# Query projection by seven half-width products in an attention kernel on one core

### What is the reference?

```python
qkv = jnp.einsum('bnc,cd->bnd', xf, W_qkv)
qkv = qkv.reshape(B, -1, h, 3 * C)
q, k, v = jnp.split(qkv, 3, axis=-1)
atten = jnp.einsum('bihd,bjhd->bijh', q, k) * scale
atten = jax.nn.softmax(atten, axis=2)
res = jnp.einsum('bijh,bjhd->bihd', atten, v)
res = res.reshape(B, -1, h * C)
res = jnp.einsum('bnd,dc->bnc', res, W_out) + b_out
res = res + xf
```

### What was edited?

From the fifth group of queries on (g = 5 to 63), the queries too are made by seven products of 2 x 2 blocks, each of three matmuls of 256 columns: 21 in all. Their left operands are the blocks of A and four sums of them, kept in the new `a_c`; their right operands are blocks and sums of the turned image that the score products already use. Products 1, 2, 6, 5, 7 and 4 are in the unit u = 0, spread over three places in it, product 3 between the first two quarters of the weighing in the unit u = 1. ScalarE copies out three times 256 columns, and VectorE joins four blocks from PSUM. The high part moves from GpSimd to ScalarE, in two pieces of 3 and 4 blocks, and the low part on VectorE is cut the same way, the second piece in the next unit. At the start, GpSimd forms the four sums of each head's A, and ScalarE and VectorE split them in the third and fourth pair; `m_w` takes the space of `wo`, and the maxima of images 4 to 7 are all taken through one buffer, later. The scale of A is 2^12 instead of 2^14. The diff, cut to its core:

```diff
@@ tensor
+            def q_product(k, half, name):
+                bank, o, left, (t, n, c) = {
+                    "1": (0, 0, (a_w, 0), (0, 0, 0)), "2": (0, 1, (a_w, 2), (0, 0, 1)),
+                    "6": (0, 0, (a_c, AS2), (1, 0, 1)), "5": (1, 0, (a_c, AS1), (1, 0, 0)),
+                    "7": (0, 0, (a_c, AS3), (1, 1, 0)), "4": (1, 1, (a_w, 3), (1, 1, 1)),
+                    "3": (1, 0, (a_c, AS4), (0, 1, 1))}[name]
+                head = (k % HEADS) * (CT * C)
+                par = ((k // HEADS) % 2) * (4 * 4 * BANK)
+                for l, r in parts():
+                    rhs = x_turn[:].rearrange("p a n c q -> p (a n c q)")[
+                        :, bass.ds(par + ((((2 * t + r) * 2 + n) * 2 + c) * BANK + half * 2 * P), 2 * P)]
+                    mm = pe.matmul(ps[:, Q_BANK + bank, o * 2 * P:(o + 1) * 2 * P],
+                                   left[0][:, bass.ds(head + (l * ASIZE + left[1] * P), P)], rhs, ...)
+                mm.then_inc(qp_made, 1)
...
+                sevens = not (first_image and k < 2) and not (last and half)
...
-                    pe.wait_ge(q_split, f + 1)
+                    pe.wait_ge(qs_split, 2 * (f - 1) + 1)
...
-                if u == 0 and later:
+                if u == 0 and sevens:
+                    weigh_tiles(k - 1, half, (4, 5, 6), 0)
...
+                    pe.wait_ge(added, GT * (f - 2) - 1)
+                    q_product(k + half, 1 - half, "1")
+                    q_product(k + half, 1 - half, "2")
+                elif u == 0 and later:
...
                     for t in (0, 1):
                         weigh(k_of, 1 - half, t, 0)
+                        if t == 0 and sevens:
+                            pe.wait_ge(q_joined, 4 * seven(g) + SUM["21"])
+                            q_product(k + half, 1 - half, "3")
...
+                elif u == 0:
+                    pe.wait_ge(qs_split, 2 * (f - 1) + 2)
                 score_product(k, half, u, "6", U_BANK, S2, (1, 0, 1), False)
...
+                if u == 0 and sevens:
+                    weigh_tiles(k - 1, half, (7,), 0).then_inc(y_made, 1)
+                    weigh_tiles(k - 1, half, (4, 5, 6), 1)
...
+                elif u == 0 and sevens:
+                    pe.wait_ge(q_joined, 4 * seven(g) + SUM["11"])
+                    q_product(k + half, 1 - half, "6")
+                    pe.wait_ge(added, 1 + GT * (f - 2))
+                    q_product(k + half, 1 - half, "5")
+                    weigh_tiles(k - 1, half, (7,), 1).then_inc(y_made, 1)
+                    pe.wait_ge(qu_copied, 3 * seven(g) + COPY["u2"])
+                    q_product(k + half, 1 - half, "7")
+                    q_product(k + half, 1 - half, "4")
...
@@ scalar
+            def q_part(g, par, i):
+                s7 = g - FIRST_SEVEN
+                first, end = ((0, 3), (3, 7))[i]
+                if i == 0:
+                    act.wait_ge(q_joined, 4 * s7 + SUM["12"])
+                else:
+                    act.wait_ge(q_summed, 4 * g)
+                act.activation(q_t[:, par, 0, first:end]..., q_s[:, first + 1:end + 1, :]..., ACT.Copy)
+            def q_run(g, name):
+                s7 = g - FIRST_SEVEN
+                act.wait_ge(qp_made, 7 * s7 + {"u1": PRODUCT["2"], "u2": PRODUCT["6"], "u3": PRODUCT["7"]}[name])
+                if name == "u1":
+                    act.wait_ge(qs_split, 2 * (g - 1))
+                act.activation(q_s[:, Q_COPY[name], :], ps[:, Q_BANK, 0:2 * P], ACT.Copy, scale=Q_DOWN)
...
                     exps(n - 1, 1 - half if u == 0 else half, 1 - u, 1)
+                if u == 0 and sevens:
+                    q_run(f + 1, "u1")
                 copy(m, "u2", "6", 1, "12")
...
                     y_part(f - 2, 0)
+                if u == 1 and sevens:
+                    q_part(f + 1, 1 - half, 0)
                 copy(m, "u3", "7", 2, "21")
+                if u == 0 and sevens:
+                    q_run(f + 1, "u2")
+                    q_run(f + 1, "u3")
+                if u == 1 and sevens:
+                    q_part(f + 1, 1 - half, 1)
...
                 exps(n, half, u, 0)
-                if u == 0 and not (last and half) and later:
-                    q_copy(f + 1, 0, Q_BANK)
-                    q_copy(f + 1, 1, Q_BANK + 1)
+                if u == 0 and sevens:
+                    y_part(f - 2, 1)
@@ vector
+            def q_join(g, name):
...
+                dve.scalar_tensor_tensor(out=q_s[:, out_, :], in0=ps[:, Q_BANK + bank, o * 2 * P:(o + 1) * 2 * P],
+                                         scalar=Q_DOWN, in1=q_s[:, run, :], op0=ALU.mult, op1=ALU.add)
+            def q_low(g, par, i, plain):
+                first, end = ((0, 3), (3, 7))[i]
...
                     finish_unit(n - 1, 1 - half if u == 0 else half)
+                    if u == 0:
+                        q_low(f, half, 1, first_image and f < FIRST_SEVEN)
                     probs_part(n - 1, 0)
+                    if u == 1 and sevens:
+                        q_join(f + 1, "12")
+                        y_part(f - 2, 1)
...
+                if u == 0 and sevens:
+                    q_join(f + 1, "11")
...
-                    q_part(f + 1, 1 - half)
+                    q_low(f + 1, 1 - half, 0, not sevens)
...
                 bias_of(n, half, 0, "21")
-                if u == 0 and later:
+                if u == 0 and sevens:
+                    q_join(f + 1, "22")
+                    q_join(f + 1, "21")
+                elif u == 0 and later:
                     y_part(f - 2, 1)
@@ gpsimd
+            def c_sums(h, base):
+                a11, a21, a12, a22 = (a_raw[h][:, b * P:(b + 1) * P] for b in range(4))
+                s2, s3, s4, s1 = (a_sums[h][:, b * P:(b + 1) * P] for b in range(4))
+                pool.tensor_tensor(s1, a21, a22, ALU.add).then_inc(c_summed, 1)
...
-                pool.wait_ge(q_summed, base + 4)
-                pool.sem_inc(pool_begun, 1)
-                pool.tensor_copy(q_t[:, par, 0]..., q_s[:, 1:8, :]...).then_inc(q_high, 1)
+                if not sevens:
+                    pool.wait_ge(q_summed, base + 4)
+                    pool.sem_inc(pool_begun, 1)
+                    pool.tensor_copy(q_t[:, par, 0]..., q_s[:, 1:8, :]...).then_inc(q_high, 1)
```

More of the change, by code:

```diff
@@ L27 @@
 TOP = 2.0 ** 14
+A_TOP = 2.0 ** 12
 X_TOP = 2.0 ** 12
@@ L36 @@
 A11, A22, A12, S1, S2, S3, S4 = range(7)
+FIRST_SEVEN = 5
+AS2, AS3, AS4, AS1 = range(4)
 PRODUCT = {"1": 1, "2": 2, "6": 3, "5": 4, "7": 5, "4": 6, "3": 7}
 COPY = {"u1": 1, "u2": 2, "u3": 3}
+Q_COPY = {"u1": 0, "u2": 1, "u3": 2}
 SUM = {"11": 1, "22": 2, "21": 3, "12": 4}
@@ L122, in attention, with late_quarter @@
         stage_flat = stage[:].rearrange("p b q -> p (b q)")
-        a_raw = [None, stage_flat[:, 0:BANK], stage_flat[:, BANK:2 * BANK], wqk[:, 1, HEADS - 1, :]]
-        seen = {4: wo[:].rearrange("p s c -> p (s c)"), 5: m_raw}
-        seen[6], seen[7] = seen[4], seen[5]
+        def late_quarter(i):
+            return x_nat[:, 4 + i].rearrange("p l b q -> p (l b q)").bitcast(F32)
+        a_raw = [late_quarter(3), a_spare[:], stage_flat[:, BANK:2 * BANK], wqk[:, 1, HEADS - 1, :]]
+        a_sums = [a_raw[0], a_raw[1], late_quarter(2), a_raw[3]]
+        m_w = wo[:].rearrange("p s c -> p (s c)").bitcast(F16)
+        seen = {b: m_raw for b in range(SLOTS, B)}
         def image(slot):
@@ L285, in load, with see_next @@
                              x_dram[bass.ds(b, 1)].rearrange("b p t c -> p (b t) c")).then_inc(x_loaded, 16)
-            def see_next(b, first_half):
-                sp.wait_ge(maxima_taken, first_half)
+            def see_next(b):
+                if b == SLOTS:
+                    sp.wait_ge(m_split, HEADS)
+                else:
+                    sp.wait_ge(maxima_taken, 2 * (b - 2))
                 sp.sem_inc(sp_begun, 1)
@@ L297, in turn_pair @@
                     sp.wait_ge(a_made, HEADS)
+                turn_unit(2 * k, 0, 0, early)
+                if first and k == 2:
+                    see_next(5)
                 if first and k == 3:
-                    see_next(7, 8)
-                turn_unit(2 * k, 0, 0, early)
+                    see_next(7)
                 turn_unit(2 * k, 0, 1, early)
@@ L309, in turn_pair @@
                     sp.wait_ge(m_made, HEADS)
+                turn_unit(2 * k + 1, 1, 0, early)
+                if first and k == 1:
+                    see_next(4)
                 if first and k == 2:
-                    see_next(6, 6)
-                turn_unit(2 * k + 1, 1, 0, early)
+                    see_next(6)
                 turn_unit(2 * k + 1, 1, 1, early)
@@ L315, in turn_pair @@
                     turn_quarter(k, i, par)
[L316 to L320, removed]
             def turn_image(b, prep, loads):
@@ L410, in q_bank, with seven @@
                 mm.then_inc(q_made, 1)
+            def seven(g):
+                return g - FIRST_SEVEN
+            def q_product(k, half, name):
```

(172 more changed lines are left out.)

60 lines of the change are left out of this document (34 added, 26 removed).

### Where does the old version spend its time?

The page is one execution under the profiler, slowest core; times in us unless marked ns, Lnnn a source line. Parts: engine busy times, 40 slices in busy tenths (PEclk is TensorE's granted clock), DMA queues, the critical chain, the costliest instruction groups (busy, mean ns, idle before and its releaser), DMA issues. The chain is left out here.

```text
span 1626.7 us, 31056 instructions
## 1 busy us (share of the span) xinstructions
PE 1607.6 (99%) x8211; PEld 811.7 (50%) x8211; DVE 1135.8 (70%) x2343; ACT 963.9 (59%) x1445; POOL 643.4 (40%) x635
## 2 busy tenths in 40 slices
PE   8999999999999999999999999999999999999998
PEld 5454444544544544545545545445445445445454
DVE  6888877667667667667666676676676676676674
ACT  5766555655665565565565566556556656655653
POOL 2275423553434544334534335534335544312120
PEclk9999999999999999999999999999999999999999
DMA  8567665565455564455554555545545554554543
GB/s 238 95 124 145 122 110 93 97 130 120 84 105 109 104 130 89 90 125 104 119 96 88 125 118 100 104 90 110 106 94 97 103 117 83 107 87 77 114 93 78
DMA packets 628259, 175.73 MB, mean 108 GB/s; under 512 B 604545, under 2 KB 627201, under 8 KB 628225
## 3 DMA queue, kind: packets, MB, share of 16 engines
q1 hardware_dynamic: 628224, 175.32, 54.5%
HBM read 16.91 MB, written 8.39 MB: 16 GB/s over the span
## 5 line engine op out<-in xcount | busy, mean ns | idle before, releaser
L442 PE MATMUL ps<-probs_t,x_nat 128*128 128x512 f16 x3072 | 714.4, 379 | 0.1
L392 PE MATMUL ps<-x_turn,q_t 128*128 (+1 forms) x2688 | 643.8, 379 | 7.4 <-DVE q_t L944 2.6
L733 ACT ACTIVATE wqk<-score,exp_bias,exp_scale 128x1024 f16<-128x1024 f32 x256 | 316.9, 1238 | 345.8 <-DVE exp_bias L1019 345.7
L957 DVE TENSOR_TENSOR wqk<-score,wqk 128x1024 f16<-128x1024 f32 x256 | 322.7, 1261 | 280.0 <-ACT score L735 279.6
L442 PEld LDWEIGHTS ps<-probs_t,x_nat 128*128 (+1 forms) x3072 | 300.5, 98 | 349.3 <-issue 0.3
L392 PEld LDWEIGHTS ps<-x_turn,q_t 128*128 128x128 f16 x2688 | 261.4, 98 | 313.5 <-issue 9.0
L727 ACT ACTIVATE wqk<-ps 128x512 f32<-128x512 f32 x384 | 225.7, 588 | 277.0 <-PE ps L392 277.0
L1216 POOL TENSOR_TENSOR q_s<-q_s 128x256 f32<-128x256 f32 x63 | 51.0, 809 | 848.2 <-ACT q_s L714 848.2
L735 ACT ACTIVATE score<-score,exp_bias,exp_scale 128x1024 f32<-128x1024 f32 x256 | 314.6, 1229 | 0.0
L991 DVE CUSTOM_DVE_ANT_0 score<-wqk,ps 128x512 f32<-128x512 f32 x256 | 175.1, 685 | 69.7 <-ACT wqk L727 28.5
L991 DVE CUSTOM_DVE_ANT_0 score<-wqk,ps,row_max 128x512 f32<-128x512 f32 x256 | 190.6, 745 | 47.0 <-PE ps L392 24.3
(11 more groups left out here) (101 smaller groups left out, 745.0 us busy)
## 6 DMA issues: line engine op xcount, KB each, us to landing
probs_t<-wqk SPq DMA_TRANSPOSE x512, 3.1
x_res<-in_x_dram SPq DMA_DIRECT2D x7, 1024.0 KB, 5.7
out_dram<-x_res SPq DMA_DIRECT2D x7, 1024.0 KB, 4.6
wqk<-in_L_conv_W_qkv_dram SPq DMA_DIRECT2D x4, 512.0 KB, 7.7
wo<-in_x_dram SPq DMA_DIRECT2D x2, 1024.0 KB, 6.3
wv<-in_x_dram SPq DMA_DIRECT2D x2, 1024.0 KB, 6.6
x_res<-in_x_dram SPq DMA_DIRECT2D x2, 512.0 KB, 6.0
wv<-in_L_conv_W_qkv_dram SPq DMA_DIRECT2D x2, 512.0 KB, 4.9
```

The source lines that it names most:

```text
L392: mm = pe.matmul(ps[:, bank, :], q_t[:, half, l, left, u * P:(u + 1) * P], x_blocks(k, g, r, n, c), start=(begin and (l, r) == (0, 0)), st ...
L442: mm = pe.matmul(ps[:, Y_BANK + c, :], lhs, probs_t[:, half_of, r, j, :], start=(j == 0 and (l, r) == (0, 0)), stop=(j == JT - 1 and (l, r ...
L733: act.activation(probs_n[:, row, 0, :], score[:, row, :], ACT.Exp, bias=exp_bias[:, row:row + 1], scale=exp_scale[:, half:half + 1]).then_ ...
L957: dve.tensor_tensor(probs_n[:, row, 1, :], score[:, row, :], probs_n[:, row, 0, :], ALU.subtract).then_inc(probs_split, 1)
```

### What were the times without the change?

| | before |
|---|---|
| median of three | 1629.63 us |
| the profiled execution, its span | 1628.51 us, 1626.7 us |
| TensorE (PE) busy | 1607.6 us, 99% |
| TensorE weight loads (PEld) busy | 811.7 us, 50% |
| VectorE (DVE) busy | 1135.8 us, 70% |
| ScalarE (ACT) busy | 963.9 us, 59% |
| GpSimd (POOL) busy | 643.4 us, 40% |
| granted TensorE clock, mean | 0.998 |

### What was expected?

The prediction took TensorE to bound the kernel, busy for all 600 us between 800 and 1400 us. From 1629.6 us it subtracted 17.7 for fewer columns and added 2 for the start: 1614 us, between 1609 and 1622.

### Did it help?

Run time went down by 0.87%.

The changed kernel took 1615.53 us (median of four, 1614.61 to 1616.11), against 1629.87 us for the kernel before in the same comparison: 14.3 us less, a ratio of 0.9913 with a 95% interval of 0.9896 to 0.9931. The profiled execution took 1616.11 us, its span 1613.9 us.

What follows compares the result with a forecast made beforehand.

Steps and rivals of the forecast that it cites:

- main term: TensorE's stream from the fifth group on: fewer columns gain 0.30 us a group, 17.7 us over 59 groups.
- The distance of short matmuls: Queries on TensorE: 0.109 us per 256-column matmul, so 21 take 2.29 us where twelve of 512 columns took 2.59.
- The strongest way to slower: Short matmuls at 0.15 us, or a new wait per unit; at 0.15, near 1663 us; slower by over 0.2%: 0.08.
- The load on the other engines: Per group, VectorE rises from 16.9 to about 19 us, ScalarE from 14.7 to about 17; no steady stall expected.
- the bound: VectorE's four joins of 256 columns per group: 0.48 us each at most, 1.9 us a group.
- Each new signal: TensorE's waits before product 6, product 7 and score product 6: releasers done about a microsecond or more earlier.
- The loss in the first images: First 200 us, VectorE busy 84 of 100 us: joins, sums of A and their splitting cost 2 us.
- the first term: The 17.7 us gained by fewer TensorE columns in the 59 groups from the fifth on.
- the second: The 2 us taken back for the first 200 us, where VectorE is busiest.
- the sum: Whole kernel: 1629.6 - 17.7 + 2 = 1614 us.

### Why was the prediction right in its main term, and what it mis-sized?

**The main cause.** The queries' seven products feed TensorE 5376 columns a group instead of 6144, and TensorE's stream is the time of this kernel. A group fell from 24.635 to 24.338 us; 59 groups make 17.5 us. With one product made twice, so that the columns were those of before again while all the rest of the change stayed, the kernel took 1634.58 us, slower than before (ratio 1.0036, interval 1.0022 to 1.0049): the relief of GpSimd and the new order of the low parts bring nothing of the gain.

**The distance of short matmuls** was said to be 0.109 us against 0.216 for 512 columns, so 17.7 us for 59 groups. The trace after has just that, 0.65 us for six. The strongest way to slower, that short matmuls with two addresses computed in the loop don't keep this distance, did not come. The Trainium skill, "TensorE: Matmul & The Clock Gate", section "Back-to-back issue gap", gives the gap of isolated matmuls of N columns at the full clock as N/2.4 + 2.5 ns, thus 109 ns at 256 columns and 216 at 512; by that rule, the trace agrees. The same section's about 131 ns for each of a stream of weight loads and matmuls of 512 columns does not hold here: the stream here, with a new weight load before each matmul, ran at 216 ns.

**The load on the other engines** was put at about 19 us of VectorE and 17 of ScalarE in a group, with no steady wait. Between 800 and 1400 us VectorE was busy for 475.96 us and ScalarE for 411.98, which by groups of 24.34 us is 19.3 and 16.7; TensorE was busy for all 600. A join took 421 ns and not the 477 of the bound. Each new signal was to be ready about a microsecond or more before TensorE needs it. That is so for the second low piece: it starts at 811.35 and takes 1.22 us, and the score product that waits for it starts at 813.61. It is not so for ScalarE's copy before product 7:

```profile
819.32 0.38 ACT L837 ACTIVATE q_s<-ps 128x256 f32<-128x256 f32 x1 [0.30 <-PE ps L452]
```

It ends at 819.70 and product 7 starts at 820.09, so this signal came 0.39 us early. No wait followed, but the margin was less than half of what was said. With two matmuls left out of every group the kernel took 1604.23 us, 11.3 less, and TensorE still had no wait in the steady groups.

**The loss in the first images** was the term that was mis-sized: 2 us were taken back for it, and the medians show 14.3 us of gain out of 17.7, thus 3.4, of which 0.2 belong to the steady groups. The 2 us were set and not worked out; beside them stood only that TensorE lost 2 us there already. That the time came within 1.5 us of the forecast is owed to the first term and, for the second, to luck. TensorE's waits between 60 and 250 us rose from 3.3 to 6.1 us. The prediction looked for them in the joins and in the sums of A; most were for the second piece of the low part. It now stands in the next unit, also in the four groups that are still made by twelve matmuls: at 76.6 us behind a split of A, two searches for maxima of the weights and the last join of the scores, at 103.0 us behind the additions to the output, the split of M and that join. There TensorE stood for 1.52 and 1.60 us. Yet this piece is not a loss that could be undone alone. With both pieces taken early in those groups, the two waits went and the time stayed (1616.78 us, ratio 0.9921 against 0.9913): TensorE then waited 2.0 us for the split sums of A. The old waits had covered this one: in the changed kernel VectorE works without idle time from 120.83 us to the end of that split, which started at 133.63 us with the late piece and at 133.54 with the early one. Searching the maxima of the later images in a quarter of the elements left the waits (5.6 us) and the time (1614.26 us, ratio 0.9907) as they were, but these searches stand outside that stretch: the two ahead of it took 1.6 us less, and VectorE only stood idle for longer. In the stretch three instructions of 1024 elements, which take 1.22 us each where GpSimd rests, took 1.95 us and, two together, 3.72 us beside GpSimd's preparation of the next image: about 2.0 us more than alone. The kernel before shows the same there, with 1.95 and 1.80 us for two of them. No run took anything out of this stretch or moved GpSimd's work, so which part of it costs the time stays open.

**What was not in the sum** is the clock at the start. In the profiled execution of the changed kernel it was 0.76 of full between 43 and 50 us, after 2.32 us of idle TensorE, and 22 matmuls there took 1.7 us longer than in the kernel before, where it stayed at 1.00 after the same idle time. Whether the change has a part in this is open. The same idle of 2.32 us stands at this place in all six traces; behind it the clock was at 1.00 in the kernel before and in the changed kernel with two matmuls of each group left out, and between 0.76 and 0.79 in the four others of the changed kernel. There is one trace of the kernel before. The traced spans differ by 12.8 us and the medians by 14.3; that of the kernel before is of an execution 1.4 us faster than its median, that of the changed kernel of one 0.6 us slower.

### What carries over to other kernels?

Where TensorE has no idle time, count its columns and read the distance of a matmul at the new width from one that the kernel already has: that gave 17.7 us here where the steady gain was 17.5. Then look at the first groups apart, where the engines do preparation besides, and follow the busiest other engine through every stretch in which it has no idle time; here, moving one signal of such a stretch earlier only brought out the next. Before work is taken away as a test, see from the trace that it lies in such a stretch. A gain by fewer columns can be tested cheaply by adding the columns again as a product made twice, which keeps every other part of the change in place.

### What did the runs show of the hardware that was not expected?

VectorE's subtraction of the low part of the probabilities took 1.24 us on average before (1236 ns from 300 to 1500 us) and 1.44 us after (1442 ns), with not one element more and with GpSimd less busy. The timeline of the kernel after shows what changed: GpSimd's sums now fall into it. VectorE:

```profile
799.71 1.22 DVE L1134 TENSOR_TENSOR wqk<-score,wqk 128x1024 f16<-128x1024 f32 x1 [0.82 <-ACT score L858]
...
803.03 1.62 DVE L1134 TENSOR_TENSOR wqk<-score,wqk 128x1024 f16<-128x1024 f32 x1 [1.16 <-ACT score L858]
```

and the last of GpSimd's sums of that group:

```profile
802.84 0.73 POOL L1431 TENSOR_TENSOR q_s<-q_s 128x256 f32<-128x256 f32 x1
```

The subtraction that ran alone took 1.22 us, the one that began at 803.03, while GpSimd's last sum ran from 802.84 to 803.57, took 1.62. In the first images the low piece of 1024 elements took 1.95 us at 100.92, with GpSimd's preparation beside it, and 1.22 us at 811.35 without; these 0.7 us may be part of the wait at 103.0, which no run tested. The Trainium skill, "SBUF — State Buffer", section "Who interferes with whom", states that a VectorE instruction with two inputs in SBUF contends with a GpSimd instruction that reads SBUF, and that the order of issue decides which of the two waits. The trace agrees in direction: the second to start was the longer one, by 0.4 us, with 0.54 us of GpSimd's sum left when it began. No run here moved GpSimd's sums to see the 1.22 us come back.

One wait of 2.0 us in dense traffic of matmuls was followed by a lower clock: with both low pieces taken early in the first groups, the granted clock, full until then, was 0.70 between 134.4 and 140 us, a mixture of the levels of 1.2 and 2.4 GHz, and nine matmuls took 3.08 us instead of 2.11. That is one execution, and the wait is not shown to be the cause: behind the idle of 2.32 us at 43 us the clock stayed at 1.00 in two of six traces.
